# First attention of a four-layer kernel: f32 scores and transposed probabilities, or three-part bf16 scores of 72 rows and column-tiled values

## The edit

- q and k are each written as three bf16 parts in the order (chunk of four heads, depth, head), stored to DRAM and loaded again as 72 rows for each head (9 pairs of parts by 8 depths). One bf16 matmul over 72 rows replaces an f32 one.
- For each of four chunks of heads a "scan" forms the scores with queries on partitions for their maxima alone; the negated maxima, in three bf16 parts, are turned ("top"). "Weigh" forms the scores once more with keys on partitions, adds the maxima with a second matmul (`pick`), and ScalarE takes exponentials of whole banks. No probability is turned.
- The values carry a column of ones for the row sums. Four heads' products write four groups of 32 partitions of one bank (`tile_position`), in f32; "out" turns the sums back.
- Every chunk has its own buffer for q and k, laid over memory of later stages. The loads of the first experts' weights follow between the slots, those of the ternary weights after the last weigh slot of both halves. Set-up on GpSimd and the small loads are reordered, the biases bq and bk come through a transpose of their own, and ORDER is a new string of 371 phases (325 before).

```diff
+HC4 = 4
+CHUNKS = HEADS // HC4
+SPLIT = 9 * HD
+SPLIT_COLS = 3 * HC // 2
+
+
+def slots0():
+
+    out = [("scan", 0, i) for i in range(6)] + [("top", 0, 0)]
+    for c in range(CHUNKS):
+        weigh, scan = [("weigh", c, i) for i in range(6)], [("scan", c + 1, i) for i in range(6 if c + 1 < CHUNKS else 0)]
+        out += weigh[0:2]
+        for i in range(4):
+            out += scan[i:i + 1] + [weigh[i + 2]]
+        out += scan[4:6]
+        if scan:
+            out.append(("top", c + 1, 0))
+        out.append(("out", c, 0))
+    return out
+
+
+SLOTS0 = slots0()
+AT0 = {s: k for k, s in enumerate(SLOTS0)}
+HEAD0 = 4
+N0 = HEAD0 + len(SLOTS0) + 1
...
+        FCw = sb("FC", [P, NT * HEADS * (HD + 1)])
+        FC = FCw[:, 0:NT * P].rearrange("p (t d) -> p t d", t=NT)
+        values0 = FCw[:, :].rearrange("p (t h e) -> p t h e", t=NT, h=HEADS)
...
+        q_rows = [nc.dram_tensor(f"q_rows{u}", [CHUNKS, 3, HD, HC4, HC], BF16).ap() for u in range(2)]
+        k_rows = [nc.dram_tensor(f"k_rows{u}", [CHUNKS, 3, 3, HD, HC4, HC], BF16).ap() for u in range(2)]
...
-        def probs(u, s):
-
-            return tmp[:, u, :] if s % 3 == 2 else big[:, u, s % 3, :]
+        def parts0(u, which):
+
+            at = E0 * I0 + SPLIT_COLS * (2 * u + which)
+            return w_big[:, at:at + SPLIT_COLS].bitcast(BF16).rearrange("p (i t) -> p i t", i=3)
+
+        def q_chunk(u, c):
+
+            if c < 2:
+                home = qm[:, u, 2 * c:2 * c + 2, :].rearrange("p a c -> p (a c)")
+            else:
+                home = (w1t, w2t)[u][:, 8 * (c - 2):8 * (c - 1), :].rearrange("p a c -> p (a c)")
+            return home.bitcast(BF16).rearrange("p (h t) -> p h t", h=HC4)
+
+        def k_chunk(u, c):
+
+            home = late[:, u, c, :] if c < 2 else w12n[:, 8 * (2 * u + c - 2):8 * (2 * u + c - 1), :].rearrange("p a c -> p (a c)")
+            return home.bitcast(BF16).rearrange("p (h t) -> p h t", h=HC4)
+
+        zeros = w14[:, 0:1, 0, :]
+        pick = w14[:, 1, :, :].rearrange("p b d -> p (b d)").bitcast(BF16).rearrange("p (h k) -> p h k", h=HC4)
+
+        def by_depth(i):
+
+            return tmp[:, 1, P * i:P * (i + 1)]
+
+        def by_chunk(w):
+
+            return w.rearrange("p (c h d) -> p c d h", c=CHUNKS, h=HC4), "p (c d h) -> p c d h"
+
+        def tops(u):
+
+            return big2[:, u, 0:256].bitcast(BF16)
+
+        def summed(u):
+
+            return big2[:, u, HC:2 * HC]
+
+        def exps(u, n):
+
+            return big[:, u, n % 4, :]
...
+            def store_chunk(u, c, which):
+                if which == "k":
+                    for i in range(3):
+                        sp.dma_start(k_rows[u][c, :, i].rearrange("j d h t -> (d h) j t"), parts0(u, 0)[32 * c:32 * (c + 1), :, :]).then_inc(S(f"stored{u}_{c}"), 16)
+                else:
+                    sp.dma_start(q_rows[u][c].rearrange("i d h t -> (d h) i t"), parts0(u, 1)[32 * c:32 * (c + 1), :, :]).then_inc(S(f"stored{u}_{c}"), 16)
+
+            def load_chunk(u, c):
+                sp.wait_ge(S(f"stored{u}_{c}"), 64)
+                sp.dma_start(k_chunk(u, c)[0:SPLIT, :, :], k_rows[u][c].rearrange("j i d h t -> (j i d) h t")).then_inc(S(f"ld{u}_{c}"), 16)
+                for j in range(3):
+                    sp.dma_start(q_chunk(u, c)[24 * j:24 * (j + 1), :, :], q_rows[u][c].rearrange("i d h t -> (i d) h t")).then_inc(S(f"ld{u}_{c}"), 16)
...
+            def l0_attention(L, u):
+                yield
+                need(sp, "kp", u)
+                store_chunk(u, 0, "k")
+                yield
+                need(sp, "qp", u)
+                store_chunk(u, 0, "q")
+                store_chunk(u, 1, "k")
+                load_chunk(u, 0)
+                store_chunk(u, 1, "q")
+                yield
+                load_chunk(u, 1)
+                for c in (2, 3):
+                    store_chunk(u, c, "k")
+                    store_chunk(u, c, "q")
+                yield
+                for k, (what, c, i) in enumerate(SLOTS0):
+                    if k in (0, 2):
+                        load_chunk(u, 2 + k // 2)
+                    if u == 0 and k == 4:
+                        load(w_r0[:, :], a["L0_ffn_Wr"], "ld_r")
+                    if u == 0 and k >= 8 and k % 4 == 0 and k // 4 - 2 < E0:
+                        e = k // 4 - 2
+                        if e == 0:
+                            for c in range(CHUNKS):
+                                sp.wait_ge(S(f"stored1_{c}"), 64)
+                        load(w0g[:, e, :], a["L0_ffn_Wg"][e], f"ld_e{e}")
...
+                if u == 1:
+                    for v in range(2):
+                        sp.wait_ge(S(f"s_ps{v}"), AT0["weigh", CHUNKS - 1, 5] + 1)
+                    load(w1n[:, 0, :, :], a["L1_ffn_shared_w1"].rearrange("(k p) d -> p k d", p=P), "ld_w1")
+                    load(w1n[:, 1:E1, :, :], a["L1_ffn_expert_w1"].rearrange("e (k p) d -> p e k d", p=P), "ld_w1")
...
+            def chunk_free(u, k):
+
+                if k == 0:
+                    need(pe, "q0", u)
+                    need(pe, "k0", u)
+                elif k == 2:
+                    need(pe, "v0", u)
+                elif k >= 3:
+                    what, c, i = SLOTS0[k - 3]
+                    pe.wait_ge(S(f"{dict(scan='red', top='top', weigh='ex', out='od')[what]}{u}"), 6 * c + i + 1 if what in ("scan", "weigh") else c + 1)
+
+            def att_scan(u, k, c, i):
+
+                if i == 0:
+                    pe.wait_ge(S(f"ld{u}_{c}"), 64)
+                b, g = i // 3, i % 3 - 1
+                n, heads = (P, range(HC4)) if g < 0 else (2 * P, (2 * g, 2 * g + 1))
+                o = bank(u, k % 3).rearrange("p (h k) -> p h k", k=n)
+                q0 = 256 * b + n - P
+                for j, h in enumerate(heads):
+                    mm(o[:, j, :], q_chunk(u, c)[0:SPLIT, h, q0:q0 + P], k_chunk(u, c)[0:SPLIT, h, 256 * b:256 * b + n], j == 0, False)
+                mm(o[:, :, n - P:n], ident_b[:, :], causal_b[:, :, :].to_broadcast([P, len(heads), P]), False, True).then_inc(S(f"s_ps{u}"), 1)
+
+            def att_top(u, k, c):
+
+                pe.wait_ge(S(f"mp{u}"), c + 1)
+                for t in range(HT):
+                    last = mm(bank(u, k % 3)[0:3 * HC4, P * t:P * (t + 1)], mparts[:, u, t, :], ident_b[:, :])
+                last.then_inc(S(f"s_ps{u}"), 1)
+
+            def att_weigh(u, k, c, i):
+
+                if i == 0:
+                    pe.wait_ge(S(f"top{u}"), c + 1)
+                b, g = i // 3, i % 3
+                k0 = 256 * b + P * (g // 2)
+                q0, n, heads = (256 * b + P, P, range(HC4)) if g == 2 else (256 * b, 2 * P, (2 * g, 2 * g + 1))
+                o = bank(u, k % 3).rearrange("p (h q) -> p h q", q=n)
+                for j, h in enumerate(heads):
+                    mm(o[:, j, :], k_chunk(u, c)[0:SPLIT, h, k0:k0 + P], q_chunk(u, c)[0:SPLIT, h, q0:q0 + n], j == 0, False)
+                    mm(o[:, j, :], pick[0:SPLIT, h, :], tops(u)[0:SPLIT, q0:q0 + n], False, False)
+                mm(o[:, :, 0:P], ident_b[:, :], causal_t[:, :, :].to_broadcast([P, len(heads), P]), False, True).then_inc(S(f"s_ps{u}"), 1)
+
+            def att_values(u, c, i):
+
+                if i % 3 == 0:
+                    return
+                pe.wait_ge(S(f"ex{u}"), 6 * c + i + 1)
+                if i == 1:
+                    if c:
+                        pe.wait_ge(S(f"sum{u}"), c)
+                    else:
+                        need(pe, "qt", u)
+                b, last = i // 3, i % 3 == 2
+                t, q0, n = (2 * b + 1, 256 * b + P, P) if last else (2 * b, 256 * b, 2 * P)
+                for h in range(HC4):
+                    src = exps(u, 6 * c + i)[:, P * h:P * (h + 1)] if last else exps(u, 6 * c + i - 1 + h // 2)[:, n * (h % 2):n * (h % 2 + 1)]
+                    ins = mm(bank(u, 3)[32 * h:32 * h + HD + 1, q0:q0 + n], values0[:, tok(t, u), HC4 * c + h, :], src,
+                             not last, last, tile_position=(0, 32 * h))
+                ins.then_inc(S(f"pv{u}"), 1 if last else 2)
+
+            def att_out(u, k, c):
+
+                pe.wait_ge(S(f"sum{u}"), c + 1)
+                for t in range(HT):
+                    last = nc.tensor.transpose(bk(u, k % 3)[:, t, :], summed(u)[:, P * t:P * (t + 1)], ident[:, :])
+                last.then_inc(S(f"s_ps{u}"), 1)
...
+                nc.scalar.activation(FB[:, cols(u)], bank(u, 1), ACT.Relu, bias=bqk[:, 1:2])
+                made(nc.scalar.activation(parts0(u, 0)[:, 0, :], bank(u, 1), ACT.Relu, bias=bqk[:, 1:2]), "k0", u)
...
+                    if what == "top":
+                        act.wait_ge(S(f"s_ps{u}"), k + 1)
+                        copy(tops(u)[0:3 * HC4, :], bank(u, k % 3)[0:3 * HC4, :]).then_inc(S(f"top{u}"), 1)
+                    elif what == "weigh":
+                        n = 6 * c + i
+                        act.wait_ge(S(f"s_ps{u}"), k + 1)
+                        if n >= 4:
```

(156 more changed lines are left out.)

313 lines of the change are left out of this document (132 added, 181 removed).

## What the kernel has to compute

```python
def _L0_xattn_ref(query, key, value, Wq, bq, Wk, bk, Wv, bv, gamma, beta):   # key = value = ctx_1024
    q = relu(query @ Wq + bq); k = relu(key @ Wk + bk); v = relu(value @ Wv + bv)
    qh, kh, vh = (z.reshape(B, S, 16, 8) for z in (q, k, v))
    scores = jnp.einsum('bqhd,bkhd->bhqk', qh, kh) / jnp.sqrt(jnp.float32(8))
    scores = jnp.where(causal, scores, NEG)
    probs = jax.nn.softmax(scores, axis=-1)
    out = jnp.einsum('bhqk,bkhd->bqhd', probs, vh).reshape(B, S, 128)
    return _layer_norm(out + q, gamma, beta)
...
x = x + tanh(g_xattn[0]) * _L0_xattn_ref(_layernorm(x), ctx_1024, ctx_1024, ...)
x = x + tanh(g_ffn[0]) * _L0_ffn_ref(_layernorm(x), ...)   # 9 experts, 2 a token, inner width 352
x = x + tanh(g_xattn[1]) * _L1_xattn_ref(...)
x = x + tanh(g_ffn[1]) * _L1_ffn_ref(...)                  # ternary weights, 8 experts and a shared one
...                                                        # layers 2 and 3
```

## Where the time went without the edit

| | before |
|---|---|
| time, median of 3 runs | 596.57 us (595.56 to 596.64) |
| the profiled execution, time / span | 596.72 us / 595.0 us |
| busy: PE / weight load / DVE / ACT / POOL | 468.6 / 404.2 / 372.5 / 230.3 / 74.8 us |
| PE busy in 60 to 100 us, granted clock | 39.85 of 40 us, 1.00 |
| PE busy in 100 to 140 us, granted clock | 31.43 of 40 us, 0.74 |
| PE busy in 140 to 180 us, granted clock | 35.63 of 40 us, 0.75 |
| mean granted clock | 0.861 |

### Profiler output for the unedited kernel

One profiled execution on the slowest core, in us unless ns is written; L12 is line 12 of the kernel. 1 busy time (PEld: TensorE's weight loads), 2 busy tenths in 40 slices (PEclk: granted clock), 3 DMA queues, 4 the chain that ended last, 5 costly groups with the idle time before them and its releaser, 6 DMA issues.

```text
span 595.0 us, 9086 instructions
## 1 busy us (share of the span) xinstructions
PE 468.6 (79%) x3045; PEld 404.2 (68%) x3045; DVE 372.5 (63%) x1207; ACT 230.3 (39%) x656; POOL 74.8 (13%) x101
## 2 busy tenths in 40 slices
PE   4899999778888899777789987686747726699890
PEld 3699999667778798766668866464534424488790
DVE  3787877767674364564486577697787776525111
ACT  1554554313233323130572655232612323176460
POOL 4000000000513201423100000001000010301122
PEclk9999999776678999797889998796896775698796
DMA  5984000000160662457110000000000000240532
GB/s 123 280 282 130 2 3 0 2 1 0 37 180 19 181 177 82 128 165 257 51 53 2 0 1 2 0 2 1 0 0 1 0 1 1 66 121 24 171 94 66
DMA packets 56691, 40.21 MB, mean 68 GB/s; under 512 B 4515, under 2 KB 53318, under 8 KB 56646
## 3 DMA queue, kind: packets, MB, share of 16 engines
q1 hardware_dynamic: 53478, 35.90, 20.5%
q0 software_dynamic: 1536, 3.15, 1.6%
q10 hardware_dynamic: 1632, 0.59, 0.4%
HBM read 31.89 MB, written 7.73 MB: 67 GB/s over the span
## 4 chain that ended last, share of the span: by engine, by line
PE 47%; DVE 28%; issue 10%; POOL 5%; DMA 4%; ACT 3%; SPq 2%; POOLq 0%; DVEq 0%
PE ps L592 39%; PE ps L680 3%; POOL rstd L531 3%; DVE X L1574 2%; DVE st L1327 2%; DVE xs L1306 2%; DVE XN L1311 2%; PE ps L634 1%; DVE sc L1424 1%; POOL xs_rows L550 1%; DVE qm L1311 1%; DVE big L1410 1%; DVE qm L1306 1%; PE ps L617 1%; DVE tmp L1306 1%
## 5 line engine op out<-in xcount | busy, mean ns | idle before, releaser
L531 POOL TENSOR_TENSOR rstd<-veps,neg_half 128x4 f32<-128x4 f32 x22 | 22.3, 1015 | 377.1 <-DVE veps L1310 328.9
L592 PE MATMUL ps<-FB,qm 128*128 128x256 f32 (+1 forms) x256 | 62.9, 373 | 2.5 <-DVE FD L1306 1.7
L592 PEld LDWEIGHTS ps<-FC,big 128*128 128x128 f32 x420 | 58.6, 211 | 1.8 <-ACT big L1047 0.8
L592 PE MATMUL ps<-FC,big 128*128 128x8 f32 (+1 forms) x420 | 57.6, 259 | 1.1 <-DVE big L1410 0.7
L1118 ACT ACTIVATE big<-ps,nmx 128x128 f32<-128x128 f32 (+1 forms) x88 | 36.2, 416 | 52.6 <-DVE nmx L1310 52.2
L1424 DVE TENSOR_REDUCE sc<-ps 128x2 f32<-128x256 f32 (+1 forms) x64 | 35.4, 554 | 23.5 <-PE ps L592 23.4
L592 PE MATMUL ps<-qm,w_big 128*128 128x128 f32 x344 | 47.6, 290 | 0.2 <-ACT big L1148 0.2
L592 PEld LDWEIGHTS ps<-FB,qm 128*128 128x128 f32 x256 | 42.4, 208 | 5.7 <-issue 3.3
L592 PEld LDWEIGHTS ps<-qm,w_big 128*128 128x128 f32 x344 | 44.7, 206 | 0.9 <-ACT big L1148 0.4
L592 PEld LDWEIGHTS ps<-w2t,big 128*128 128x128 f32 x312 | 38.3, 196 | 4.8 <-ACT big L1169 1.8
L592 PE MATMUL ps<-w2t,big 128*128 128x128 f32 x312 | 39.4, 280 | 1.7 <-DVE X L1574 0.9
(11 more groups left out here) (321 smaller groups left out, 970.2 us busy)
## 6 DMA issues: line engine op xcount, KB each, us to landing
w_big<-in_L_ffn_W SPq DMA_DIRECT2D x16, 256.0 KB, 6.0
big<-xs_rows SPq DMA_DIRECT2D x12, 256.0 KB, 3.3
ys_rows<-big SPq DMA_DIRECT2D x12, 256.0 KB, 2.5
w12n<-in_L_ffn_W SPq DMA_DIRECT2D x9, 256.0 KB, 4.1
xs_rows<-big SPq DMA_DIRECT2D x2, 1024.0 KB, 10.7
w_big<-in_L_ffn_Wg SPq DMA_DIRECT2D x9, 176.0 KB, 3.1
w_big<-in_L_ffn_Wu SPq DMA_DIRECT2D x9, 176.0 KB, 3.2
w_big<-in_L_ffn_Wd SPq DMA_DIRECT2D x9, 128.0 KB, 3.1
```

The costliest lines, as they stand in the source:

```text
L531: nc.gpsimd.tensor_tensor(rstd[:, k, :], veps[:, k, :], neg_half[:, :], ALU.pow).then_inc(S("rstd"), 1)
L592: return nc.tensor.matmul(o, l, r, start=start, stop=stop)
```

## Timing with the edit

Change in run time: -3.4%.

The changed kernel takes 575.59 us (median of 4, 572.31 to 577.45) against 596.07 us (median of 4, 593.91 to 596.64): a ratio of 0.9657, 95% interval 0.9604 to 0.971, 20.5 us less. The profiled execution took 574.71 us, its span is 573.0 us.

What follows compares the result with a forecast made beforehand. The prediction took TensorE to bound the first attention, with 24 to 55 us of its work going. It expected 50 us off TensorE and some waits, less 12 us: about 37 us net, so 559 us, range 535 to 585.

Steps and rivals of the forecast that it cites:

- The new attention costs TensorE 60 us, or 91 us if the column tiles don't overlap: First attention, TensorE: eight chunks at 60 us, 91 us without overlap, against 115 us for the old form.
- The value products: First attention, per half and chunk of four heads: 3,072 f32 columns, 1.3 us if the four column tiles run together, else 5.2.
- the scores with their maxima: First attention, per half and chunk of four heads: scan, weighing and maxima, all bf16 at 0.42 ns a column, 5.8 us.
- by the score price: Value products: each f32 column priced from the old f32 score products, at about 1.7 ns.
- The scores start 10 to 14 us later, with nothing to fill it: Before the first scores: split, store and reload through DRAM with three VectorE steps add 10 to 14 us, early.
- VectorE is no new limit: First attention: 48 reductions of 512 take VectorE 27 us, or some 35 us with their greater width.
- About 37 us net, most of which reaches the end because the later sublayers shift as a whole: Whole kernel: 50 us off TensorE and some waits, less 12 us given back; most of the gain reaches the end.
- the late ternary weights: After the attention: weights loaded last push VectorE work into the next stages; in the unfavourable case they hold them by 15 us.
- All columns were priced at 2.4 GHz: First attention, TensorE: costs taken from timeline starts at the 2.4 GHz level, bf16 at 0.42 ns a column.

## Afterwards

### Why the direction was right and the size was not

**The main cause.** The kernel is 20.5 us faster because the new form of the first attention takes about 47 us of TensorE work out of a stage that TensorE bounds, and keeps the engine at 2.4 GHz in its dense stretch. By the starts of the matmuls at full clock the old form costs 115 us, the new one 68 us. From first score to x updated for half 1 the attention takes 108.8 us instead of 151.6. In the kernel before TensorE waits for nothing from 40 to 92 us, so there no order of the phases could have made it shorter. That TensorE sets the time in the new form too was shown in the stretch at full clock by adding a second mask to every score bank: 5.9 us of columns in it made it 5.5 us longer. It does not hold for the whole attention: the 13.8 us of masks added in all left the kernel's time where it was (ratio to the kernel before 0.9641, interval 0.9566 to 0.9717, against 0.9657 without them).

**"The new attention costs TensorE 60 us, or 91 us if the column tiles don't overlap."** The mechanism was right: four tiles of 256 columns take 0.55 us where four plain f32 products would take 1.88 us. The term was 8 us too low. The value products cost 1.8 us a chunk of heads and not 1.3, and the scores with their maxima 6.3 us and not 5.8. The 1.7 ns that an f32 column was priced at, "by the score price", is lower than that price: 0.53 us for two products of 128 columns are 2.1 ns a column, and 0.47 us for one of 256 are 1.8 ns.

**"The scores start 10 to 14 us later, with nothing to fill it."** The first score starts at 27.8 instead of 21.3 us, only 6.5 us later, so this term was too high. But the loads also hold the next chunks: after the first wait of 5.5 us TensorE waits for them three more times up to 51 us, 3.3 us together. With the rows stored at once from zeros, so that no store waited for the projections and the split, the first score started at 21.5 us and the kernel took 565.9 us, 10 to 11 us less. That the loss at the end lies within the forecast's 10 to 14 us is in part luck: that run keeps the stores and the loads, so it prices the wait for the parts and not the whole trip.

**"VectorE is no new limit."** Right: the 48 maxima took 31.9 us, and VectorE was busy 11.0 of 20 us from 60 to 80 us. But where half 0 ends, VectorE works through half 0's normalising and its update of x before it takes half 1's next maxima, and TensorE stands idle 4.17 us for them.

**"About 37 us net, most of which reaches the end because the later sublayers shift as a whole."** This is the step that failed. The attention of half 1 did finish 36.3 us earlier, which is the forecast. Half 0's finished only 30.9 us earlier, and the first expert block starts behind half 0's ranks and scatter, 31.5 us earlier. From there the later sublayers didn't shift as a whole: up to the second layer's feed-forward block the changed kernel takes 137.7 us and the kernel before 130.0 us, and from there to the end 296.8 and 295.0 us. The main reason is the new order of phases, which the forecast didn't look at. With the old order put back from the end of half 1's attention on, all else as changed, the kernel took 565.84 us, 10 to 11 us less, and its ratio to the kernel before was 0.9466. The two stretches then took 134.0 and 293.2 us. So the order explains 3.7 of the 7.7 us lost in the first of them; the cause of the other 4 us is open. In the first stretch TensorE is idle 26.4 instead of 30.6 us with the old order; in the second the 3.6 us come with a granted clock of 0.85 instead of 0.83. The forecast's other suspect, the late ternary weights, was not tried by itself; they came as late in that run (their loads are asked for at 140.6 instead of 141.6 us), so their being late is not what those 10 to 11 us are.

**What the forecast left out: the clock.** All columns were priced at 2.4 GHz. From 102 to 130 us, where half 1 is alone, the granted clock is 0.57, and 5 of 28 us are idle between the dependent steps. Before it fell the engine stood idle for the maxima that VectorE took late (in brackets the idle time, and what ended it):

```profile
103.48 0.40 PE L721 MATMUL ps<-w2t,w12n 72*128 72x256 bf16 x1 [4.17 <-DVE sc L1622]
```

The granted clock was 1.00 from 98 to 99.4 us and 0.50 from 103.4 to 111 us. The kernel before also had a sagging end of the stage (0.83 from 93 to 133 us, 0.64 from 133 to 170 us), so this is no loss against it, but with the waits for the loads at the start it is why the attention takes 103 us from first score to last output for 68 us of work. Doubling the masks cost nothing there: 33.1 instead of 34.3 us, at a higher granted clock (0.79 instead of 0.64). It also shows how near the change was to another result. The old form with one-part bf16 scores, 37 us less TensorE work by the same prices, took 616.5 us, 3% more than the kernel before, with TensorE at 1.2 GHz and 20.00 of 20 us busy; the same kernel with 20.5 us of masks added took 594.4 us, with a granted clock of 1.00 from 40 to 100 us.

What stays open: how much of the 36 us is due to each part of the new form (no transposes, bf16 scores, tiled values), since no run took one of them alone with the clock held up; what the new order does inside the attention, since no run has the new form with the old order there; where the other 4 us behind the attention go; and whether old order and an earlier start of the scores add up to 22 us.

### What to carry to other kernels

Before pricing a change of TensorE's work at full clock, ask what the granted clock will be with the new mixture. Here the transposes and 8-column products ran at 1.00 with f32 scores between them, at 0.50 with short bf16 scores, and at 1.00 again with these and useless masks, which were worth 22 us. When a change shortens one stage of an interleaved kernel, look at the order of the phases behind it in the same breath: here the new order gave back about 10 of the 31 us that the attention had won. Where one half's last steps and the other's next ones share VectorE, try putting first those that TensorE waits for (no run here did): 4.17 us of idle TensorE stand ahead of the slow end of this attention. Price a trip through DRAM from the first store to the last chunk's load, not to the first score alone.

### What was not expected of the hardware

- In the old form with one-part bf16 scores, TensorE with 20.00 of 20 us busy for 60 us on end (40 to 100 us) and a granted clock of 0.50 all the while, after it had fallen between 21 and 23 us, where the engine paused for 1.74 us among its first steps; in the kernel before, with f32 scores in the same places, the clock was 1.00 in those windows.
- In the same kernel 192 more matmuls of 256 bf16 columns brought the clock back to 1.00 from 40 to 100 us and the time from 616.5 to 594.4 us.
- Four column tiles in f32, 9 columns wide, 256 long: 0.55 us for all four, against 0.47 us for one f32 product of 256 columns and a 128 x 128 stationary operand in the kernel before.
